# One mask product of 512 columns ahead of each head's two score products

**Trace summary.** How to read it: one execution, slowest core, us unless ns; L and a number is a source line. 1 busy time by engine, 2 the same in 40 slices (tenths; PEclk the granted TensorE clock), 3 DMA queues, 4 the chain that set the end, 5 groups by cost and what they waited for, 6 DMA issues and landing times. The chain is left out here.

```text
span 1476.7 us, 41031 instructions
## 1 busy us (share of the span) xinstructions
PE 1370.7 (93%) x11824; PEld 1196.9 (81%) x11824; DVE 1028.5 (70%) x3787; ACT 1075.4 (73%) x3236; POOL 877.1 (59%) x1002
## 2 busy tenths in 40 slices
PE   3779999999999999999999999999999999999973
PEld 3558888888888888888888888888888888888863
DVE  5667677777777776777777777777777777777642
ACT  1557777777787777778777777877877787787741
POOL 2005666666566666656666665666666566666566
PEclk9789999999999999999999999999999999999997
DMA  8355554456555455556545555644555565455500
GB/s 245 108 151 137 158 151 134 132 157 152 156 158 148 133 133 158 155 152 163 146 133 139 152 159 145 170 142 131 142 149 160 143 172 140 136 142 144 152 8 14
DMA packets 231015, 210.46 MB, mean 143 GB/s; under 512 B 29536, under 2 KB 230400, under 8 KB 230912
## 3 DMA queue, kind: packets, MB, share of 16 engines
q1 hardware_dynamic: 230912, 209.47, 51.4%
HBM read 150.68 MB, written 8.39 MB: 108 GB/s over the span
## 5 line engine op out<-in xcount | busy, mean ns | idle before, releaser
L749 ACT ACTIVATE Pb<-bias,nmax 128x256 f32<-128x256 f32 x1024 | 511.2, 504 | 176.1 <-DVE nmax L969 153.7
L969 DVE CUSTOM_DVE_ANT_0 bias<-pS,bias 128x256 f32<-128x256 f32 x1024 | 388.9, 419 | 113.2 <-PE pS L511 84.3
L521 PE MATMUL pT<-ident,Pb 128*128 128x128 f32 x2048 | 311.2, 275 | 6.8 <-DVE PT L850 3.2
L510 PE MATMUL pS<-Ks,Qs 128*128 128x256 f32 x1024 | 303.2, 355 | 13.8 <-DMA Ks<-qk 10.4
L511 PE MATMUL pS<-mneg,ident_b 128*128 128x256 bf16 x1024 | 273.1, 285 | 0.0
L510 PEld LDWEIGHTS pS<-Ks,Qs 128*128 128x128 f32 x1024 | 201.2, 196 | 68.1 <-issue 29.1
L521 PEld LDWEIGHTS pT<-ident,Pb 128*128 128x128 f32 x2048 | 238.9, 141 | 13.8 <-ACT PT L724 5.2
L478 PE MATMUL M<-hT,w_hl 128*128 128x256 f32 x1536 | 212.6, 288 | 3.2 <-DVE hT L1028 2.0
L478 PE MATMUL M<-w_hl,g_hl 128*128 128x256 f32 x1536 | 206.2, 287 | 4.6 <-POOL g_hl L430 4.6
L724 ACT ACTIVATE PT<-pT 128x512 f32<-128x512 f32 x352 | 205.1, 583 | 0.0
L749 ACT ACTIVATION_READ_ACCUMULATOR Pb<-bias,nmax 128x1 f32 x1024 | 197.8, 193 | 0.0
(11 more groups left out here) (137 smaller groups left out, 2343.4 us busy)
## 6 DMA issues: line engine op xcount, KB each, us to landing
bias<-fside SPq DMA_DIRECT2D x256, 512.0 KB, 4.7
Qs<-qk SPq DMA_DIRECT2D x384, 64.0 KB, 2.7
Ks<-qk SPq DMA_DIRECT2D x384, 64.0 KB, 2.6
src<-x SPq DMA_DIRECT2D x32, 256.0 KB, 4.9
out<-u SPq DMA_DIRECT2D x32, 256.0 KB, 4.9
mask_w<-mask SPq DMA_DIRECT2D x32, 64.0 KB, 4.4
PT<-W SPq DMA_DIRECT2D x1, 1024.0 KB, 10.0
grids<-B_grid SPq DMA_DIRECT2D x3, 256.0 KB, 6.0
```

The source lines that it names most:

```text
L510: mm(pS[n % 2][:, t, :], Qs[:, hd // 2, t * P:(t + 1) * P], Ks[:, hd, :], start=True, stop=False)
L521: last = nc.tensor.transpose(pT[n % 2][:, k, t * P:(t + 1) * P], Pb[:, n % P_RING, t, k * P:(k + 1) * P], ident[:])
L749: act.activation(Pb[:, n % P_RING, t], bias[:, n // GROUP % 2, n % GROUP, t], ACT.Exp, scale=-1.0, bias=nmax[:, n, t:t + 1], accum_out=sum ...
L969: dve.tensor_tensor_reduce(out=bias[:, n // GROUP % 2, n % GROUP, t], in0=pS[n % 2][:, t], in1=bias[:, n // GROUP % 2, n % GROUP, t], scal ...
```

**Old kernel.**

| what | value |
|---|---|
| median time of 3 runs | 1478.05 us |
| profiled execution, own time / span | 1478.45 / 1476.7 us |
| mean granted TensorE clock | 0.981 |
| PE busy (matmuls) | 1370.7 us, 93%, 11824 instructions |
| PEld busy (weight loads) | 1196.9 us, 81% |
| ACT / DVE / POOL busy | 1075.4 / 1028.5 / 877.1 us |
| DMA | 143 GB/s mean |

**Task.**

```python
q = (x @ Wq + bq).reshape(B, S, N_HEAD, HEAD_DIM).transpose(0, 2, 1, 3)   # k and v alike
scores = jnp.einsum('bhqd,bhkd->bhqk', q / math.sqrt(HEAD_DIM), k)
scores = scores + attention_bias
scores = jnp.where(src_mask, -jnp.inf, scores.astype(jnp.float32))
probs = jax.nn.softmax(scores, axis=-1)
ctx = jnp.einsum('bhqk,bhkd->bhqd', probs, v)
...                       # output projection, norm, feed-forward, residuals, then the stencil
```

**Modification.** The loop over the two query halves keeps only the score product. The mask product is taken out of it, covers both halves in one instruction of 512 columns, and comes first, so it is the one that opens the accumulation; the second score product closes it. The waits ahead of it and the signal behind it are unchanged.

```diff
                 hd = head_of(n)
+                mm(pS[n % 2][:], ident_b[:], mneg[:, par], start=True, stop=False)
                 for t in range(NT):
-                    mm(pS[n % 2][:, t, :], Qs[:, hd // 2, t * P:(t + 1) * P], Ks[:, hd, :], start=True, stop=False)
-                    last = mm(pS[n % 2][:, t, :], ident_b[:], mneg[:, par, t, :], start=False, stop=True)
+                    last = mm(pS[n % 2][:, t, :], Qs[:, hd // 2, t * P:(t + 1) * P], Ks[:, hd, :], start=False, stop=(t == NT - 1))
                 last.then_inc(s_S, 1)
```

**Outcome.** New time over old: 0.9884, so faster.

The changed kernel takes 1461.63 us (median of 4 runs, 1460.76 to 1463.04), the kernel before 1478.43 us beside it: 16.8 us less, a ratio of 0.9884 with a 95% interval of 0.9872 to 0.9896. The profiled execution's span went from 1476.7 to 1459.2 us.

The account below looks back on a forecast made before the run. TensorE was taken to bound the kernel; 8.7 us from fewer starts and 2 us from a cheaper load after waits made 10.7 us, about 70% reaching the end: 7.5 us less, 1470.5 us, range 1460 to 1480.

Parts of the forecast that it names:

- a clear gain: Whole kernel: faster by over 0.2%, chance 0.67, against 0.24 for within 0.2% and 0.09 for slower by over 0.2%.
- That TensorE bounds the loop and that its savings mostly reach the end: Five stretches between 300 and 1300 us: TensorE busy 194.96 to 195.87 of every 200 us, so most savings reach the end.
- That a head saves 17 ns for one load and one product start fewer, 8.7 us in all,: Score and mask products, 512 times: one start fewer saves a third of about 0.05 us, 0.017 us a head, 8.7 us.
- That the first load after a wait, now bf16 and not f32, brings another 2 us: First load after waits for DVE's maxima, some 70 in the run: 96 ns replaces 196; a third of 0.1 us, 2 us.
- That 70% of the saving reaches the end: Whole run: of 10.7 us saved, about 70% reaches the end, 7.5 us, since TensorE's neighbours have waits of fixed length.
- The way to the other side: Second score load, 196 ns, hides behind one 0.12 us product; 0.07 us shows per head, adding 27 us, 1505 us.

**Why the prediction was right in direction and range and too small in size.**

The forecast was 1470.5 us, 7.5 us less; the kernel gained 16.8. The forecast gave chances of 0.67 to a clear gain. In the regular part of the run an iteration, one sequence with its 16 heads, went from 42.974 to 42.462 us, 0.512 less.

*That TensorE bounds the loop and that its savings mostly reach the end* held. TensorE is busy 195 of every 200 us before and 194 after, at a granted clock of 1.00.

*That a head saves 17 ns for one load and one product start fewer, 8.7 us in all,* was of the right size, with some luck: the rows gave a bound of 0.05 us, and the third of it was a guess. Between the same neighbours an ordinary head takes 22 ns less. With the number of products alone changed (mask last, one product of 512 columns) an iteration of 16 heads took 0.176 us less, 11 ns a head or 5.6 us over 32 sequences, and the whole run 7.7 us less.

*That the first load after a wait, now bf16 and not f32, brings another 2 us* is the term that failed. It holds the main cause of the result: behind each of four groups of context products in a sequence the next load has nothing to hide behind, and that it is now the bf16 one took 104 ns off each place, 13 us in the run before losses. The prediction counted 46 such waits in 1000 us, those the profile puts down to DVE's maxima, and gave each a third of the 0.1 us between the two loads. Neither number was right:

- There are four in each sequence, 128 in the run. Another 47 of them stood in the same list of waits under "issue", with the same 0.41 us, and were left out. The maxima had been ready 1.9 to 4.2 us before; what holds the load back is the group of context products ahead of it. With those moved ahead of the transposes of the probabilities, the gap moved to these transposes and the change was worth only 0.282 us an iteration instead of 0.512. Which property of the context products does it stays open: their weights are 32 columns wide, but two other products per sequence with 32-column weights left only 12 ns ahead of the next score load.
- All of the difference counts, since the load there has nothing to hide behind: 186 ns of f32 weights against 96 ns of bf16 ones, and with the order alone changed the span from the last context product to the first transpose fell from 904 to 800 ns. That is 4 x 0.104 = 0.42 us an iteration, or 13 us in the run, where 2 were forecast.

With the order alone changed (mask first, still four products) the kernel took 1470.78 us, 10.2 less than before, and an iteration 0.303 us less: 59% of the loop's 0.512, while ordinary heads got no shorter between the same neighbours, 609 ns against 605.5. With the number alone changed it was 0.176. Order and number together make 0.479 of it. By place, the change at the four heads behind context products alone gave 0.291 us an iteration, at the other twelve alone 0.225.

The Trainium skill, "TensorEngine Tiling (Array Packing)", section Key Properties, says that changing the tiling mode drains TensorE. The 0.41 us behind each context group, whatever comes next, would fit that, but no run here shows that these groups are in another mode. "TensorE: Matmul & The Clock Gate" in the Trainium skill, section Weight-path perf modes, gives weights of 128 columns that are not FP32 a load about twice as fast; the rows agree, 96 ns against 186.

*That 70% of the saving reaches the end* was about right, though the number had no row behind it. The spans in the trace add up to 4 x 0.104 + 16 x 0.0225 = 0.78 us an iteration, and the loop gained 0.51, 66%. What went missing shows in the load engine's waits from 300 to 1300 us (engine, line, waited for, us, times, longest), for ACT's normalised rows and for DVE, first before and then after:

```profile
PEld M L486 <- ACT xn L690: 25.4, 23, 1.1
PEld M L478 <- DVE th L1033: 6.6, 23, 0.3
```

```profile
PEld M L486 <- ACT xn L690: 29.8, 24, 1.2
PEld M L478 <- DVE th L1033: 10.0, 23, 0.5
```

Together they grew by about 0.3 us an iteration, where 0.27 went missing.

*The way to the other side*, a second score load that shows 0.07 us in each head because only one product hides it, did not come: ordinary heads got shorter, not longer.

What stays open: the whole-run times are noisier than the loop. The change at the twelve ordinary heads alone took 1468.65 us, 12.4 less, of which the loop explains 7.2; its four executions ran at mean granted clocks of 0.977 to 0.983, those of the kernel before at 0.975 to 0.978. And what it is in the context products that holds the next load back was not tested.

**What to carry to other kernels.**

Look for the places where weight loads cannot hide, as behind the context products here, count them by the gap itself under whatever name the view gives its releaser, and put the product with the cheapest weights there. Check a named wait against the time at which the thing waited for was ready. In a loop, compare the time of one iteration and spans with the same ends; whole-run times and single gaps carry the start, the end and the way starts are recorded.

**What the runs showed of the hardware.**

Behind a group of sixteen context products, with 32-column weights and outputs in four 32-partition strips, the load engine stood idle for 0.41 us each time, whether score, mask or transpose weights came next. Behind two transposes with 32-column weights it stood idle for 12 ns. A first load that was exposed in this way took 0.186 us with f32 score weights and 0.096 us with the bf16 identity.

Joining two 256-column products into one of 512, with one weight load fewer, saved 22 ns between the same neighbours, 11 ns of it in the time of the loop.

Recorded starts are uneven around bf16 products. In ordinary heads before, a score product starts 39 ns behind the mask product ahead of it, and the next mask product 206 ns behind that score product, while two products always take 0.245 us. An even pace would be 0.12 us each, so I read the start behind a bf16 product as recorded some 0.08 us early; no run shows it apart.
